# Zeros for TensorE's opening matmuls from a constant, one input array for x, W1 and W2, and one rounding shared by two engines

**Profiler page.** One profiled execution on the slowest core, in us unless ns is written; L12 is line 12 of the kernel. 1 busy time (PEld: TensorE's weight loads), 2 busy tenths in 40 slices (PEclk: granted clock), 3 DMA queues, 4 the chain that ended last, 5 costly groups with the idle time before them and its releaser, 6 DMA issues.

```text
span 106.5 us, 1304 instructions
## 1 busy us (share of the span) xinstructions
PE 102.5 (96%) x469; PEld 84.9 (80%) x469; DVE 54.7 (51%) x99; ACT 58.9 (55%) x104; POOL 1.4 (1%) x7
## 2 busy tenths in 40 slices
PE   5999999999999999999999999999999999999990
PEld 2698888888888888888888888888888888888980
DVE  1746879865579960264227742245225920227941
ACT  5346998996689671444449480444447640440440
POOL 5000000000000000000000000000000000000000
DMA  2889899000000000005000000005000000003114
GB/s 73 247 262 259 247 368 386 32 6 0 0 0 0 6 0 0 0 6 197 0 0 0 0 0 0 0 0 197 6 0 0 0 0 0 0 0 149 48 47 150
DMA packets 5191, 7.15 MB, mean 67 GB/s; under 512 B 834, under 2 KB 3138, under 8 KB 5186
## 3 DMA queue, kind: packets, MB, share of 16 engines
q1 hardware_dynamic: 4864, 6.82, 19.3%
q10 hardware_dynamic: 290, 0.26, 0.7%
q0 software_dynamic: 32, 0.00, 0.1%
HBM read 4.99 MB, written 2.10 MB: 67 GB/s over the span
## 4 chain that ended last, share of the span: by engine, by line
PE 96%; DVE 1%; issue 0%
PE y_ps L611 13%; PE y_ps L610 13%; PE y_ps L609 13%; PE a_ps L594 12%; PE a_ps L591 12%; PE a_ps L588 12%; PE z_ps L638 3%; PE z_ps L634 3%; PE z_ps L633 3%; PE a_ps L542 2%; PE z_ps L530 2%; PE a_ps L567 1%; PE a_ps L572 1%; PE a_ps L570 1%; PE a_ps L532 1%; PE a_ps L660 0%
## 5 line engine op out<-in xcount | busy, mean ns | idle before, releaser
L409 DVE TENSOR_TENSOR h_lo<-h_full,h_hi 128x512 fp32r<-128x512 f32 x32 | 22.1, 691 | 39.4 <-ACT h_full L300 39.1
L299 ACT ACTIVATE h_hi<-a_ps,b_col 128x512 fp32r<-128x512 f32 x32 | 22.1, 692 | 33.5 <-PE a_ps L594 31.9
L609 PE MATMUL y_ps<-h_hi,v_lo 128*128 128x512 f32 x60 | 23.3, 389 | 0.0
L610 PE MATMUL y_ps<-h_hi,v_hi 128*128 128x512 f32 x60 | 23.3, 389 | 0.0
L611 PE MATMUL y_ps<-h_lo,v_hi 128*128 128x512 f32 x60 | 23.3, 389 | 0.0
L300 ACT ACTIVATE h_full<-a_ps,b_col 128x512 f32<-128x512 f32 x32 | 22.0, 688 | 0.0
L588 PE MATMUL a_ps<-x_hi,w_hi 128*128 128x512 f32 x56 | 21.8, 389 | 0.0
L591 PE MATMUL a_ps<-x_lo,w_hi 128*128 128x512 f32 x56 | 21.8, 389 | 0.0
L594 PE MATMUL a_ps<-x_hi,w_lo 128*128 128x512 f32 x56 | 21.8, 389 | 0.0
L610 PEld LDWEIGHTS y_ps<-h_hi,v_hi 128*128 128x128 f32 x60 | 11.3, 188 | 2.4
L609 PEld LDWEIGHTS y_ps<-h_hi,v_lo 128*128 128x128 f32 x60 | 11.3, 188 | 2.4
(11 more groups left out here) (78 smaller groups left out, 89.4 us busy)
## 6 DMA issues: line engine op xcount, KB each, us to landing
x_raw<-xT SPq DMA_DIRECT2D x7, 256.0 KB, 5.4
out<-o_sb SPq DMA_DIRECT2D x6, 256.0 KB, 2.1
ex_raw<-expert_w SPq DMA_DIRECT2D x2, 384.0 KB, 5.5
w_raw<-w SPq DMA_DIRECT2D x4, 128.0 KB, 2.9
w_raw<-w SPq DMA_DIRECT2D x2, 256.0 KB, 4.2
w_raw<-w SPq DMA_DIRECT2D x2, 192.0 KB, 4.2
w_raw<-w SPq DMA_DIRECT2D x1, 384.0 KB, 5.1
x_raw<-xT SPq DMA_DIRECT2D x2, 128.0 KB, 2.4
```

Of the source, the lines that this page charges most:

```text
L299: nc.scalar.activation(h_hi[:, s % H_SLOTS], a_ps[s % A_BANKS][:], ACT.Gelu, bias=b1_col[:, j:j + 1])
L409: nc.vector.tensor_tensor(h_lo[:, n], h_full[:, n], h_hi[:, n].bitcast(F32), ALU.subtract).then_inc(h_ready, 1)
L609: nc.tensor.matmul(y_ps[c][:], v_lo[:, b, j, out_cols], h_hi[:, n], start=(j == 0), stop=False)
L610: nc.tensor.matmul(y_ps[c][:], v_hi[:, b, j, out_cols], h_hi[:, n], start=False, stop=False)
```

**Timings so far.**

| what | before |
|---|---|
| time, median of 3 runs | 108.18 us (108.09 to 108.31) |
| the profiled execution: its time, its span | 108.27 us, 106.5 us |
| TensorE matmul (PE) busy | 102.5 us, 96% of the span, 469 matmuls |
| TensorE weight load (PEld) busy | 84.9 us, 80% |
| VectorE (DVE) busy | 54.7 us, 51% |
| ScalarE (ACT) busy | 58.9 us, 55% |
| GpSimd (POOL) busy | 1.4 us, 1% |
| chain of waits that ended last | PE 96%, DVE 1% |

**Task.**

```python
h  = gelu(x @ W1 + b1)
y  = concat([h @ W2 + b2, h @ We[idx] + be[idx]], axis=-1)
x1 = x + y
out = x1 + x1 @ L1[idx].T + L1_bias[idx]
```

**Patch.** TensorE no longer multiplies a tile that VectorE sets to zero. It reads a one-column constant with stride 0, waits for nothing, and does 12 zero matmuls of 128 columns and two of 512 where it did five of 512; the two of 512 into the banks of product A stay. x, W1 and W2 lie in DRAM in one array, in the order of their loads; the loads are the same in size and order. The rounding of x's second k of the first tile, one ScalarE instruction of 512 columns, becomes one of 256 columns on ScalarE and one of 256 on VectorE.

```diff
-WARM = 5
+WARM = 12
...
+def loads(NT, KI, SH):
+    x = [("x", n, hi - lo) for n, (_, _, lo, hi) in enumerate(x_pieces(NT, KI))]
+    w1 = [("w1", n, (k1 - k0) * (j1 - j0) * P) for n, (k0, k1, j0, j1) in enumerate(W1_PIECES)]
+    w2 = [("w2", n, (hi - lo) * SH) for n, (lo, hi) in enumerate(V_PIECES)]
+    return [w1[0], x[0], x[1], w1[1], x[2]] + w1[2:5] + [w2[0], w1[5]] + w2[1:] + x[3:]
...
+    def piece(name, n):
+        first = 0
+        for piece_name, m, length in loads(NT, KI, SH):
+            if (piece_name, m) == (name, n):
+                return stretch(xw, first, length)
+            first += length
...
-                sp.dma_start(x_raw[:, t, k], stretch(xT, (t * KI + k) * TOK, TOK)).then_inc(x_in[t][k], 16)
+                sp.dma_start(x_raw[:, t, k], piece("x", 1 + t * KI + k)).then_inc(x_in[t][k], 16)
...
-            act.wait_ge(warm_set, 2)
+            act.wait_ge(warm_set, 1)
             nc.scalar.activation(warm_act[:], warm_act[:], ACT.Gelu)
...
-            split_x_hi(0, 1)
+            act.wait_ge(x_in[0][1], 16)
+            nc.scalar.activation(x_hi[:, 0, 1, 0:HALF], x_raw[:, 0, 1, 0:HALF],
+                                 ACT.Copy).then_inc(x_hi_ready[0][1], 1)
...
-            nc.vector.memset(warm[:], 0.0).then_inc(warm_set, 1)
             nc.vector.memset(warm_act[:], 0.0).then_inc(warm_set, 1)
...
             split_w1_lo(1)
+            dve.wait_ge(x_in[0][1], 16)
+            nc.vector.tensor_copy(x_hi[:, 0, 1, HALF:TOK], x_raw[:, 0, 1, HALF:TOK]).then_inc(x_hi_ready[0][1], 1)
             split_x_lo(0, 1)
...
             def warm_up():
+                zeros = nc.const_aps.tensor(0.0, [P, 1], F32).bitcast(mybir.dt.bfloat16)[:, 0:1].to_broadcast([P, TOK])
                 for _ in range(WARM):
-                    nc.tensor.matmul(z_ps[0][:], warm[:, 0:P], warm[:], start=True, stop=True)
+                    nc.tensor.matmul(z_ps[0][:, 0:P], zeros[:, 0:P], zeros[:, 0:P], start=True, stop=True)
+                for _ in range(2):
+                    nc.tensor.matmul(z_ps[0][:], zeros[:, 0:P], zeros, start=True, stop=True)
                 for j in range(2):
-                    nc.tensor.matmul(a_ps[j][:], warm[:, 0:P], warm[:], start=True, stop=False)
+                    nc.tensor.matmul(a_ps[j][:], zeros[:, 0:P], zeros, start=True, stop=False)
...
-            pe.wait_ge(warm_set, 1)
             warm_up()
```

More of the change, by code:

```diff
@@ L55, in out_pieces, with two_layer_kernel @@
     return [(t, c, cols) for t in range(NT) for c in range(OC) for cols in columns(t, NT)]
-def two_layer_kernel(nc, xT, idx, w1, b1, w2, expert_w, expert_b, out):
+def two_layer_kernel(nc, xw, idx, b1, expert_w, expert_b, out):
     _, NJ = b1.shape
@@ L64, in two_layer_kernel @@
     KI = KI2 // 2
-    NT = xT.shape[0] // (KI * P * TOK)
-    SH = w2.shape[0] // (NJ * P)
+    NT = out.shape[0] // (KI * P * TOK)
     D = KI * P
-    PART = D - SH
+    PART = expert_w.shape[1] // (NJ * P) - KI * D // NJ
+    SH = D - PART
     OC = D // P
@@ L116, in two_layer_kernel @@
         idx_sb = sb("idx_sb", [1, B], I32)
-        warm = sb("warm", [P, TOK], mybir.dt.bfloat16)
         warm_act = sb("warm_act", [P, 1])
@@ L128, in z_bank, with x_hi_parts @@
             return z_ps[c] if n == 0 else a_ps[c]
+        def x_hi_parts(t, k):
+            return 2 if t == 0 and k == 1 else 1
         def x1_count(t, c, n):
@@ L190, in load_w1 @@
             def load_w1(n):
-                lo = sum((k1 - k0) * (j1 - j0) for k0, k1, j0, j1 in W1_PIECES[:n]) * P
                 k0, k1, j0, j1 = W1_PIECES[n]
-                part = stretch(w1, lo, (k1 - k0) * (j1 - j0) * P)
+                part = piece("w1", n)
                 sp.dma_start(w1_part(w1_raw, n), part.rearrange("p (k j c) -> p k j c", k=k1 - k0, j=j1 - j0))\
@@ L199, in load_w2 @@
                 sp.dma_start(w2_raw[:, lo:hi].rearrange("p j c -> p (j c)"),
-                             stretch(w2, lo * SH, (hi - lo) * SH)).then_inc(w2_in[n], 16)
+                             piece("w2", n)).then_inc(w2_in[n], 16)
             def load_x(t, k):
-                sp.dma_start(x_raw[:, t, k], stretch(xT, (t * KI + k) * TOK, TOK)).then_inc(x_in[t][k], 16)
+                sp.dma_start(x_raw[:, t, k], piece("x", 1 + t * KI + k)).then_inc(x_in[t][k], 16)
             load_w1(0)
-            sp.dma_start(x_raw[:, 0, 0, 0:HALF], stretch(xT, 0, HALF)).then_inc(x_first_in, 16)
-            sp.dma_start(x_raw[:, 0, 0, HALF:TOK], stretch(xT, HALF, HALF)).then_inc(x_in[0][0], 16)
+            sp.dma_start(x_raw[:, 0, 0, 0:HALF], piece("x", 0)).then_inc(x_first_in, 16)
+            sp.dma_start(x_raw[:, 0, 0, HALF:TOK], piece("x", 1)).then_inc(x_in[0][0], 16)
             load_w1(1)
@@ L370, in split_x_lo @@
             def split_x_lo(t, k):
-                dve.wait_ge(x_hi_ready[t][k], 1)
+                dve.wait_ge(x_hi_ready[t][k], x_hi_parts(t, k))
                 nc.vector.tensor_tensor(x_lo[:, t, k], x_raw[:, t, k], x_hi[:, t, k].bitcast(F32),
@@ L564, in first_steps @@
                         if j == 0:
-                            pe.wait_ge(x_hi_ready[0][k], 1)
+                            pe.wait_ge(x_hi_ready[0][k], x_hi_parts(0, k))
                         wait_w1_hi(n)
@@ L711 @@
     xT = x.reshape(NT, TOK, KI, P).transpose(0, 3, 2, 1)
-    xT = np.concatenate([xT[t, :, k, lo:hi].ravel() for t, k, lo, hi in x_pieces(NT, KI)])
     w1 = W1.reshape(KI, P, NJ, P).transpose(1, 0, 2, 3)
-    w1 = np.concatenate([w1[:, k0:k1, j0:j1].ravel() for k0, k1, j0, j1 in W1_PIECES])
     b1c = b1.reshape(NJ, P).T
     w2 = W2.reshape(NJ, P, D - PART).transpose(1, 0, 2)
-    w2 = np.concatenate([w2[:, lo:hi].ravel() for lo, hi in V_PIECES])
+    parts = {"x": [xT[t, :, k, lo:hi] for t, k, lo, hi in x_pieces(NT, KI)],
+             "w1": [w1[:, k0:k1, j0:j1] for k0, k1, j0, j1 in W1_PIECES],
+             "w2": [w2[:, lo:hi] for lo, hi in V_PIECES]}
+    xw = np.concatenate([parts[name][n].ravel() for name, n, _ in loads(NT, KI, D - PART)])
     we = We.reshape(E, NJ, P, PART).transpose(0, 2, 1, 3).reshape(E, P, NJ * PART)
@@ L728 @@
     arrays, aps = {}, []
-    for name, a in [("xT", xT), ("idx", idx.reshape(1, B)), ("w1", w1), ("b1", b1c), ("w2", w2),
-                    ("expert_w", expert_w), ("expert_b", expert_b)]:
+    for name, a in [("xw", xw), ("idx", idx.reshape(1, B)), ("b1", b1c), ("expert_w", expert_w), ("expert_b", expert_b)]:
         a = np.ascontiguousarray(a)
```

**After the run.** Run time stayed within half a per cent, down by 0.41%.

| what | after |
|---|---|
| time, median of 22 runs | 107.62 us (107.21 to 108.28) |
| kernel before beside it, 22 runs | 108.25 us (107.59 to 109.14) |
| ratio of the two | 0.9959, interval 0.994 to 0.9979 |
| the profiled execution: its time, its span | 107.21 us, 105.4 us |

The change makes the kernel 0.41% faster, 0.44 us of 108.25 us (0.23 to 0.65 us by the interval). The two medians lie 0.63 us apart, at the upper end of that interval; the text goes by the ratio. Executions more than 1.5% above the fastest of their kernel are left out of the ratios: 109.32 and 110.14 us of the kernel whose zeros begin late, and 210.49 us of the one without the wait for the second k. The two profiled executions lie further apart, 1.06 us, because the one of after happened to be the fastest of its 22. So the traces show how time can be won, and the ratios how much is won over many executions.

What follows compares the result with a forecast made beforehand. The prediction took TensorE to bound the kernel; an earlier start gave 0.1 us if the rise stays, 0.27 us if it moves along, with nothing for one array or shared rounding: 107.96 us, 8 times in 10 between 107.5 and 108.3 us.

Steps and rivals of the forecast that it cites:

- TensorE bounds the kernel, and only the start of the real matmuls and the place of the rise can move the end: Whole kernel: TensorE bound from first zero matmul to last product, no idle piece in the chain before the tail.
- The zeros start 0.33 us earlier and keep their length: Opening zeros: without VectorE's memset wait, start some 0.33 us earlier; 3584 columns kept, so they also end 0.33 us earlier.
- The feared 0.2 us each: Matmuls of 128 columns: a weight load before each could make them cost 0.2 us each for 0.107 us.
- the way to 108.5 us: Strongest slower case: costly 128-column matmuls end the zeros 1.1 us later, real work 0.8 us, half lost: 108.5 us.
- The data is nearly the limit, so only 0.22 us of the earlier start count: First real matmuls: x_lo ready at 4.13 us, x_hi at 4.76 us; about 0.22 us earlier slow work, worth 0.11 us.
- 0.1 us if the rise stays, 0.27 us if it moves along: Total gain: 0.1 us with TensorE's speed-up still near 6.5 us; a speed-up 0.33 us earlier adds another 0.16 us.
- The shared rounding is off the path: x_hi of second k: ready about 6.7 us for 6.9 us, but six 512-column matmuls lie between 6.83 us and its use.
- One array is worth nothing: Loads of x, W1 and W2: one array leaves bytes and order alone, so it was given nothing.
- A large win, one in ten: Start of kernel: TensorE's rise earlier by some microseconds would give 106.7 us; chance one in ten.

**Why the prediction came out right, and where its steps were off.**

The gain of 0.44 us has two causes of about equal size: TensorE is active earlier, and x, W1 and W2 in one array with the shared rounding of x's second k. With the new zeros alone, which make TensorE active 0.42 us earlier (0.79 us for 1.21 us), the kernel took 0.9981 of the time before (0.9956 to 1.0006), 0.21 us less. With the old zeros and the rest alone, one array for the loads and the shared rounding, it took 0.9976 (0.9943 to 1.0008), 0.26 us less. Multiplied this is 0.9957, nearly the whole change's 0.9959 (0.994 to 0.9979). Each of the two intervals reaches past 1, so the shares are estimates.

What the zeros act through is the rise of TensorE from 1.2 to 2.4 GHz. With the same kernel but the zeros begun at 2.18 us, and the real matmuls only 0.15 us later (4.07 us for 3.92 us), the ratio was 0.9999 (0.9967 to 1.003): the whole gain was gone, 0.43 us by the middles, and the later start explains at most 0.15 us of it. In the traces the rise came by about 5.9 us in all five kernels with zeros from 0.8 us, near 6.2 and 6.5 us in the two with zeros from 1.21 us, and near 7.6 us in this one. Whether the beginning of the activity counts or its amount is not shown, as this kernel also has 12 zero matmuls fewer. And it moved the beginning by 1.39 us; in proportion, the change's own 0.42 us would be worth 0.13 us, an estimate. So the zeros don't carry the gain alone.

The spread of the times is in keeping with both parts. Of 80 executions of the kernel before, 27 took more than 108.39 us; with zeros from 1.21 us and the rest of the change, 2 of 12; with zeros from 2.18 us, 5 of 12, two of which are left out of its ratio. Of the 58 executions of the four kernels that compute everything and have zeros from 0.8 us, none did. (The mark is the slowest of these 58 and was chosen afterwards.) The early zeros cut off the slow end. At the fast end, below 107.75 us, also chosen afterwards, it seems to be the array that parts them: 14 of 80 before and 4 of 24 with early zeros and three arrays, but 18 of 34 with early zeros and one array, and 7 of 12 with old zeros, one array and the shared rounding. A sum of three effects fitted to all executions of the kernel before, the changed kernel and the four with a part of the change gives 0.19 us for the zeros, 0.21 us for the one array and 0.11 us for the sharing, each to some 0.15 to 0.17 us: an estimate in which the first two are just clear of nothing.

How one array helps is argued, not shown: x's second k was rounded as early as 5.62 us with it and never before 6.27 us with three arrays, and when TensorE is fast early that is what it waits for (0.45 us lost in that group with the new zeros alone, 0.1 us with the whole change).

Step by step:

- *TensorE bounds the kernel, and only the start of the real matmuls and the place of the rise can move the end.* Right in direction: the chain is TensorE 97% after. It holds as long as the rise is late; with an early one the loads move the end too.
- *The zeros start 0.33 us earlier and keep their length.* Right: 0.42 us earlier, and 12 matmuls of 128 columns took 1.44 us, 0.12 us each. The feared 0.2 us each, which made up the way to 108.5 us, did not occur. The Trainium skill, page "TensorE: Matmul & The Clock Gate", section "Wait — 56ns, not 53.3ns?", gives 106.7 ns from start to start for 128 columns at the slow level; this case's 0.12 us is near it.
- *The data is nearly the limit, so only 0.22 us of the earlier start count.* The 0.22 us were not worked out from the rows; in the chain the real matmuls start 0.46 us earlier (3.92 us for 4.38 us). That x's first k would bind was right: of the 1.70 us that the first 12 matmuls took, 0.26 us are above their fast pace, and without the wait for the second k TensorE waited 0.31 us for that half of x.
- *0.1 us if the rise stays, 0.27 us if it moves along.* This is the forecast of the gain. As a size it held for the zeros alone, 0.21 us, though the interval (from 0.06 us slower to 0.48 us faster) excludes little. The picture behind it was too simple: the step took the rise of one trace, near 6.5 us, as the kernel's. It lies elsewhere in each trace. In eight traces, one of each kernel, it came before 3.9 us (the changed kernel, and the one without the wait for the second k), between 4.25 and 5.0 us (zeros alone; one engine for the rounding), near 5.9 us (three arrays) and 6.2 us (old zeros), near 6.5 us (before) and near 7.6 us (late zeros). The kernels with zeros from 0.8 us hold all the early ones, and even among them it lies from before 3.9 to about 5.9 us. The Trainium skill, the same page, section "Part 1: The HAM clock gate (the "warmup" mystery)", says that what watches the activity does not reset when a kernel starts, so that the same kernel has more or fewer slow matmuls in different runs. One trace of each kernel can't show this for a single kernel; what they show is that five kernels with the same zeros have it from before 3.9 to about 5.9 us.
- *The shared rounding is off the path.* This step failed in general. It was read from a trace with a late rise, where six whole matmuls lay before the use of x's second k. With the new zeros alone and a rise before 4.9 us TensorE lost 0.45 us in the three matmuls that need that second k and W1's. With the whole change and an earlier rise still it lost 0.1 us there, at W1's low part. What the sharing is worth on average stays open: without it the ratio was 0.9972 (0.9945 to 0.9999), against 0.9959 with it.
- *One array is worth nothing.* Put at nothing because bytes and order of the loads stay, and doubtful: the ratio without it was 0.9985 (0.9961 to 1.0008), against 0.9959 with it, and the fast executions go with it. The array and the sharing together gave 0.26 us by the middle with the old zeros (from 0.09 us slower to 0.62 us faster). This is the term that the sum lacked.
- *A large win, one in ten.* Single executions lie that far apart (1.06 us between the two profiled ones, for the 1.5 us named), but the average does not.

So the forecast of 107.96 us with 107.5 to 108.3 us held 107.62 us, near the fast end of its range. It had 0.22 us of gain, and 0.44 us came. The direction and the zeros' part were reasoned; that the time fell into the range in spite of the part put at nothing owes something to the width of the range, and to luck.

**What to carry to other kernels.**

In a kernel of about 100 us that is bound by TensorE, the first instant at which TensorE is active may be worth having, here about 0.2 us: feed its opening matmuls from something that needs no other engine. One trace gives one place of the rise; before a wait is called off the path, ask whether it still is when TensorE doubles its pace two microseconds earlier. And compare such changes by many executions and their spread, not by two profiles.

**What the runs showed that was not expected.**

The granted clock read 1.00 in every half microsecond from 3 to 8 us in both traces while the pace of matmuls changed: 12 of 256 columns took 2.45 us before and 1.70 us after. With late zeros a matmul of 512 columns took 0.43 us and then 0.23 us. The level of the first microseconds has to be read from such pairs.

When TensorE is fast early, the order of its limits turns: it stops for x's first k (0.31 us at 4.75 us without the wait for the second k), then for the second k of x and W1 (0.45 us with the zeros alone), then for W1's low parts (0.1 us after). Each of them was hidden in the trace of before, which shows no wait of TensorE after its zeros.
